# An adjacency sum with an eight-expert feed-forward: a deeper ring of gathered rows, and checks moved behind the copies of block sums

**Profiler page.** One profiled execution on the slowest core, in us unless ns is written; L12 is line 12 of the kernel. 1 busy time (PEld: TensorE's weight loads), 2 busy tenths in 40 slices (PEclk: granted clock), 3 DMA queues, 4 the chain that ended last, 5 costly groups with the idle time before them and its releaser, 6 DMA issues.

```text
span 467.4 us, 8767 instructions
## 1 busy us (share of the span) xinstructions
PE 431.2 (92%) x2555; PEld 314.6 (67%) x2556; DVE 232.6 (50%) x929; ACT 184.8 (40%) x373; POOL 129.2 (28%) x238
## 2 busy tenths in 40 slices
PE   7999994998999998899987999999999999999990
PEld 5333442444444353689976987988989898898980
DVE  4789593944828668494555332333232333323230
ACT  4577948447266667033113921212222121212210
POOL 3547230201002010421332232424233342424330
PEclk9899997999999999999998999999999999999996
DMA  8999797277675758989444536464554646464500
GB/s 320 403 415 400 293 364 323 58 293 304 255 287 179 298 245 233 416 303 389 161 108 138 209 118 192 143 207 129 186 153 168 181 148 213 129 202 138 184 14 7
DMA packets 24525, 104.08 MB, mean 223 GB/s; under 512 B 6272, under 2 KB 8374, under 8 KB 18856
## 3 DMA queue, kind: packets, MB, share of 16 engines
q1 hardware_dynamic: 20232, 93.10, 55.0%
q0 software_dynamic: 4256, 10.49, 6.9%
HBM read 97.63 MB, written 7.53 MB: 225 GB/s over the span
## 4 chain that ended last, share of the span: by engine, by line
PE 74%; DMA 8%; DVE 8%; issue 6%; ACT 1%; POOL 1%; POOLq 0%; DVEq 0%; SPq 0%; ACTq 0%
PE p_agg L815 30%; PE p_y L1012 18%; PE p_agg L999 17%; DMA x_sb<-x_rows,row_in 7%; PE p_y L856 3%; PE p_T L902 3%; PE p_T L856 2%; DMA arena<-adj 1%; DVE x_sb L1421 1%; DVE reuse L1412 1%; DVE reuse L1432 1%; ACT arena L655 1%; DVE reuse L1427 1%; DVE reuse L1088 1%; PE p_S L880 0%
## 5 line engine op out<-in xcount | busy, mean ns | idle before, releaser
L815 PE MATMUL p_agg<-arena 128*128 128x512 bf16 (+1 forms) x728 | 158.9, 374 | 7.0 <-issue 3.9
L815 PEld LDWEIGHTS p_agg<-arena 128*128 128x128 f16 x728 | 68.1, 96 | 88.7 <-issue 12.8
L999 PEld LDWEIGHTS p_agg<-x_sb,arena 128*128 128x128 f32 x1024 | 119.4, 192 | 1.9 <-ACT x_sb L769 0.3
L1012 PE MATMUL p_y<-arena,reuse 128*128 x496 | 119.2, 384 | 0.7 <-DVE reuse L1412 0.7
L999 PE MATMUL p_agg<-x_sb,arena 128*128 128x128 f32 x1024 | 119.6, 275 | 0.0
L655 ACT ACTIVATE arena<-arena 128x1536 bf16<-128x1536 uint16 (+3 forms) x52 | 82.5, 1586 | 47.3 <-DMA arena<-adj 46.4
L1012 PEld LDWEIGHTS p_y<-arena,reuse 128*128 128x128 f32 x496 | 90.6, 193 | 10.7 <-issue 0.8
L548 POOL DMA_INDIRECT x_sb<-x_rows,row_in x33 | 35.0, 1059 | 146.1 <-DVE reuse L1432 144.1
L1412 DVE TENSOR_SCALAR reuse<-p_agg,b_now 128x128 f32<-128x128 f32 x128 | 36.0, 345 | 72.5 <-PE p_agg L999 72.5
L762 ACT ACTIVATE reuse<-p_agg,b_now 128x128 f32<-128x128 f32 x128 | 36.4, 367 | 90.1 <-PE p_agg L999 90.1
L1427 DVE TENSOR_TENSOR reuse<-p_y,x_sb 128x256 f32<-128x256 f32 x31 | 13.2, 425 | 73.7 <-PE p_y L1012 73.7
(11 more groups left out here) (155 smaller groups left out, 298.8 us busy)
## 6 DMA issues: line engine op xcount, KB each, us to landing
arena<-w_exp SPq DMA_DIRECT2D x33, 1024.0 KB, 5.2
arena<-adj SPq DMA_DIRECT2D x10, 1792.0 KB, 7.5
arena<-adj SPq DMA_DIRECT2D x10, 1536.0 KB, 11.2
arena<-w_exp SPq DMA_DIRECT2D x2, 3072.0 KB, 13.4
arena<-adj SPq DMA_DIRECT2D x6, 768.0 KB, 15.0
x_rows<-rows POOLq DMA_DIRECT2D x13, 258.0 KB, 3.2
arena<-adj SPq DMA_DIRECT2D x2, 1664.0 KB, 8.4
x_sb<-x SPq DMA_DIRECT2D x3, 768.0 KB, 16.6
```

Source lines behind the costliest of these rows:

```text
L815: last = nc.tensor.matmul(p_agg[b % 2][:, f, 0:WIDTHS[b]], parts[:, k, part, f * P:(f + 1) * P], adj_half[u][:, :, k - k0, :, 1], start=k ...
L999: last = nc.tensor.matmul(p_hT[:, j, :], w1_ring[slot][:, f * HID + j * P:f * HID + (j + 1) * P], fxT[:, f, :], start=f == 0, stop=f == DK ...
L1012: last = nc.tensor.matmul(p_y[:, 0:D], hT_sb[slot][:, j, :], arena[:, bass.ds(at + j * D, D)], start=j == 0, stop=j == HB - 1)
```

**Old kernel.**

| what | value |
|---|---|
| time, median of 3 runs (lowest, highest) | 472.67 us (471.61, 472.95) |
| time of the profiled execution, its span | 469.15 us, 467.4 us |
| busy in the span: TensorE matmul, VectorE, ScalarE, GpSimd | 431.2 (92%), 232.6 (50%), 184.8 (40%), 129.2 us (28%) |
| granted TensorE clock, mean; in 68 to 80 us | 0.977; 0.74 |
| mean busy share of the DMA engines, 0 to 68, 68 to 80, 80 to 200 us | 0.94, 0.94, 0.68 |
| TensorE waits in 80 to 215 us, none of them for something the profile shows | 3 at projections, 2.8 us; 2 at sums, 2.8 us |
| gather of 241.22 us: on the chain from its issue | 5.82 us |
| end of TensorE's last matmul to the end | about 11.5 us |

**Reference program.**

```python
# x (3327, 256), adj (3327, 3327) of zeros and ones, f32
x = x + adj @ (layernorm(x) @ W) + b           # 8 heads of 32 columns, side by side
y = layernorm(x)
logits = y @ Wg + bg;  s = softmax(logits)     # 8 experts
e = argmax(s)                                  # top 1
x = x + s[e] * (relu(y @ W1[e] + b1[e]) @ W2[e] + b2[e])
```

**Patch.**

- Six row buffers `got` and six columns `row_in` instead of three; the room comes from the activations `hT_sb`, which have two buffers instead of three.
- A gather goes out four tiles ahead, before the scatter of the present tile, and without waiting for that tile to be finished.
- The loops over tiles take six tiles a turn (tiles 9 to 26); tiles 27 to 32 stand behind conditions (before: three tiles a turn, tiles 9 to 29, and 30 to 32 behind conditions). Loads of first-layer weights for tiles beyond the used ones are left out under the same conditions.
- ScalarE's checks of unit 5 come after the copy of block 1 instead of around the normalization of rows 1; each projection comes one step later.
- The gate's columns are stored in DRAM expert by expert and spread by two transfers instead of four, and the load of unit 5 is issued before the wait for that store.
- VectorE's decision 12 comes before router 0 instead of after its first two dots.

```diff
-        gate_rows = nc.dram_tensor("gate_rows", (DK, E, P), F32, kind="Internal").ap()
+        gate_rows = nc.dram_tensor("gate_rows", (1, E * D), F32, kind="Internal").ap()
...
-        hT_sb = [cut2.take(HID).rearrange("p (j t) -> p j t", t=P) for _ in range(FFN_RING)]
+        hT_sb = [cut2.take(HID).rearrange("p (j t) -> p j t", t=P) for _ in range(2)]
+        got += [cut2.take(ROW) for _ in range(ROW_RING - FFN_RING)]
...
-            sp.dma_start(gate_rows.rearrange("k e p -> e k p"), gateT[:, :, :]).then_inc(s_gatew, 16)
+            sp.dma_start(gate_rows.rearrange("a (e d) -> (a e) d", d=D), gateT.rearrange("e k p -> e (k p)")).then_inc(s_gatew, 16)
+            load_unit(5)
             sp.wait_ge(s_gatew, 16)
-            halves = (gate_low, gate_high)
-            for h in range(2):
-                for k in range(DK):
-                    sp.dma_start(halves[h][:, :, k * P:(k + 1) * P],
-                                 gate_rows[k:k + 1, h * E // 2:(h + 1) * E // 2, :].to_broadcast([P, E // 2, P])).then_inc(s_gate[h], 16)
+            for h, half in enumerate((gate_low, gate_high)):
+                sp.dma_start(half.rearrange("p e d -> p (e d)"),
+                             gate_rows[:, h * E // 2 * D:(h + 1) * E // 2 * D].to_broadcast([P, E // 2 * D])).then_inc(s_gate[h], 16)
...
-            def turn(i, k, slot):
-                pool.wait_ge(s_got[slot], 16 * k + 16)
-                stage_row_in(i + FFN_RING, slot)
-                stage_row_out(i, k, slot)
-                pool.wait_ge(s_done, i + 1)
-                gather(i + FFN_RING, slot)
-                scatter(i, slot)
-                pick_columns(i + FFN_RING, slot)
...
+            def turn(n, ahead, k=None):
+                for m in ahead:
+                    stage_row_in(m, k)
+                    gather(m, k)
+                stage_row_out(n, k)
+                scatter(n, k)
+                pick_columns(tile_no(n + FFN_RING, k), n % FFN_RING)
+
+            for n in range(EARLY_SLOTS):
+                ahead = [n + ROWS_AHEAD]
+                if n + ROWS_AHEAD == EARLY_SLOTS:
+                    ahead = []
+                if n + ROWS_AHEAD == EARLY_SLOTS + 1:
                     for slot in range(2):
                         pool.wait_ge(s_stored[slot], 16 * ((CHUNKS + 1 - slot) // 2))
                     pool.wait_ge(s_scored[1], 16)
                     pool.wait_ge(s_table, 2)
-                turn(i, i // FFN_RING, i % FFN_RING)
-            with pool.Fori(EARLY_SLOTS // FFN_RING, SLOT_TILES // FFN_RING - 1) as k:
-                for u in range(FFN_RING):
-                    turn(k * FFN_RING + u, k, u)
+                    ahead = [EARLY_SLOTS, EARLY_SLOTS + 1]
+                turn(n, ahead)
+            with pool.Fori(0, SURE_TURNS) as k:
+                for n in range(EARLY_SLOTS, EARLY_SLOTS + ROW_RING):
+                    turn(n, [n + ROWS_AHEAD], k)
...
             for i in range(CHECKS):
                 check(4, i)
             normalize_x2(0)
-            check(5, 0)
-            check(5, 1)
             normalize_x2(1)
-            check(5, 2)
-            check(5, 3)
             for b in range(1, BLOCKS - 1):
 
                 u = LAST_UNIT[b] + 1
                 keep_aggregate(b)
+                if b == 1:
+                    for i in range(CHECKS):
+                        check(5, i)
...
-                    if u == LAST_UNIT[b] + 1 and at == 3:
+                    if u == LAST_UNIT[b] + 1 and at == 4:
                         project(2 * b)
-                    if u == LAST_UNIT[b] + 1 and at == (6 if b < BLOCKS - 3 else 8):
+                    if u == LAST_UNIT[b] + 1 and at == (7 if b < BLOCKS - 3 else 8):
                         project(2 * b + 1)
...
-            with pe.Fori(EARLY_SLOTS // FFN_RING, SLOT_TILES // FFN_RING - 1) as r:
-                for u in range(FFN_RING):
-                    tile(r * FFN_RING + u, r, u, True, True)
+            with pe.Fori(0, SURE_TURNS) as k:
+                for n in range(EARLY_SLOTS, EARLY_SLOTS + ROW_RING):
+                    tile(n, k, True, True)
             used = used_tiles(pe)
-            for i in range(SLOT_TILES - FFN_RING, SLOT_TILES):
+            for i in range(SURE, SLOT_TILES):
                 with pe.If(used > i):
-                    tile(i, i // FFN_RING, i % FFN_RING, i + 1 < SLOT_TILES, i + 2 < SLOT_TILES)
+                    tile(i, None, i + 1 < SLOT_TILES, i + 2 < SLOT_TILES)
...
             finish_shifts(1)
+            decide(12)
             dve.wait_ge(s_small, SMALL)
-            router(0, 0, 2)
-            decide(12)
-            router(0, 2, DOTS)
+            router(0, 0, DOTS)
```

More of the change, by code:

```diff
@@ L52 @@
 FFN_RING = 3
+ROW_RING = 2 * FFN_RING
+ROWS_AHEAD = 4
 EXPERT_WORDS = DK * HID + HB * D
@@ L115 @@
 assert SLOT_TILES % FFN_RING == 0 and EARLY_SLOTS % FFN_RING == 0
+assert SURE <= TILES + 1 and SLOT_TILES - SURE <= ROW_RING
 assert EARLY_K * P - E * (P - 1) > (EARLY_SLOTS - 1) * P
@@ L359, in build @@
         s_clear = sem("gather_buffers_cleared")
-        s_got = [sem(f"rows_gathered{i}") for i in range(FFN_RING)]
+        s_got = [sem(f"rows_gathered{i}") for i in range(ROW_RING)]
         s_rownow = sem("tile_row_numbers_copied")
@@ L453, in load_output_weights @@
                              w_exp[e0:e1, :, W1_WORDS:EXPERT_WORDS].rearrange("e p w -> p e w")).then_inc(s_w2[n], 16)
-            for u in range(5, CHUNKS):
+            for u in range(6, CHUNKS):
                 load_unit(u)
@@ L476, in _ @@
             sp.wait_ge(s_expert, 2)
-            with sp.Fori(EARLY_SLOTS // FFN_RING, SLOT_TILES // FFN_RING) as k:
-                for u in range(FFN_RING):
-                    sp.wait_ge(s_h, k * FFN_RING + u - FFN_RING + 1)
-                    load_hidden_weights(k * FFN_RING + u, u)
-            for u in range(FFN_RING):
-                sp.wait_ge(s_w1[u], 16 * (SLOT_TILES // FFN_RING))
+            with sp.Fori(0, SURE_TURNS) as k:
+                for n in range(EARLY_SLOTS, EARLY_SLOTS + ROW_RING):
+                    sp.wait_ge(s_h, k * ROW_RING + (n - FFN_RING + 1))
+                    load_hidden_weights(k * ROW_RING + n, n % FFN_RING)
+            sp.wait_ge(s_table, 2)
+            used = used_tiles(sp)
+            for i in range(SURE, SLOT_TILES):
+                if i - FFN_RING <= SURE:
+                    sp.wait_ge(s_h, i - FFN_RING + 1)
+                    load_hidden_weights(i, i % FFN_RING)
+                else:
+                    with sp.If(used > i - FFN_RING - 1):
+                        sp.wait_ge(s_h, i - FFN_RING + 1)
+                        load_hidden_weights(i, i % FFN_RING)
+                        sp.wait_ge(s_w1[i % FFN_RING], 16 * (i // FFN_RING + 1))
+            for i in range(SURE + FFN_RING + 1 - FFN_RING, SURE + FFN_RING + 1):
+                sp.wait_ge(s_w1[i % FFN_RING], 16 * (i // FFN_RING + 1))
         @block.gpsimd
@@ L543, in _, with gather @@
             pool.memset(score_out[:, :, 1], 0.0).then_inc(s_score, 1)
-            def gather(i, slot):
+            def gather(n, k=None):
+                i, buf = tile_no(n, k), n % ROW_RING
                 pool.wait_ge(s_rownow, i + 1)
                 pool.nop(nofuse=True)
[L547 to L550, removed]
+                rows_known = EARLY_K * P if n < EARLY_SLOTS else NPAD
+                pool.indirect_dma_start(got[buf], None, x2_rows[0:rows_known, :],
+                                        bass.IndirectOffsetOnAxis(ap=row_in[:, buf:buf + 1], axis=0),
+                                        bounds_check=min(rows_known, N) - 1, oob_is_err=False).then_inc(s_got[buf], 16)
             def pick_columns(i, slot):
@@ L555, in pick_columns, with stage_row_out, stage_row_in, scatter @@
                 pool.tensor_copy(b1_now[:, slot, :], b1_sb[:, bass.ds(expert, 1), :].rearrange("p e j -> p (e j)")).then_inc(s_now, 1)
[L557 to L566, removed]
-                pool.wait_ge(s_done, i + 1)
+            def stage_row_out(n, k=None):
+                slot = n % FFN_RING
+                if n >= FFN_RING:
+                    pool.wait_ge(s_out[slot], laps(n, k))
+                    pool.nop(nofuse=True)
+                pool.tensor_copy(row_out[:, slot:slot + 1], slot_row[:, bass.ds(tile_no(n, k), 1)]).then_inc(s_pool, 1)
+            def stage_row_in(n, k=None):
+                buf = n % ROW_RING
+                if n >= ROW_RING:
+                    pool.wait_ge(s_got[buf], landings(n - ROW_RING, k))
+                    pool.nop(nofuse=True)
+                pool.tensor_copy(row_in[:, buf:buf + 1], slot_row[:, bass.ds(tile_no(n, k), 1)]).then_inc(s_rownow, 1)
+            def scatter(n, k=None):
+                slot = n % FFN_RING
+                pool.wait_ge(s_pool, tile_no(n, k) + (CONSTANTS + 1))
+                pool.wait_ge(s_done, tile_no(n, k) + 1)
                 pool.nop(nofuse=True)
@@ L580, in _ @@
                     for i in range(FFN_RING):
```

(114 more changed lines are left out.)

46 lines of the change are left out of this document (25 added, 21 removed).

**After the run.** Run time went down by 3.3%.

The changed kernel takes 455.46 us (452.94 to 459.18) against 472.48 us (471.61 to 472.95) before: 17.0 us faster by the medians. The ratio of the two is 0.967, 95% interval 0.960 to 0.973, so 3.3% faster. One execution of the kernel before, beside the last two experiments, took 1552 us and is left out of their ratios.

A forecast was written before the change was run, and what follows sets the result against it. TensorE was taken to bound the kernel almost everywhere (busy 92% of the span). Gains of 6.5 + 2.5 + 4.5 + 3 = 16.5 us, less 2.5 us, gave a forecast of 458.7 us, range 453 to 466.

The forecast's parts named there:

- The kernel is bound by TensorE, and only its idle stretches count: Whole kernel: TensorE is busy for 92% of the span, so only removing its idle stretches gains time.
- The early wait: Before block 1's first projection: copying before unit 5's checks saves 5 + 1.5 = 6.5 us; 2 us of waiting stay.
- The clock's 1.5 us: At block 1's first projection, 3.47 us instead of 1.97 at granted clock 0.74: 1.5 us counted as gain.
- Three later projections: Three projections after block 1's first wait 2.8 us together; one step more (0.93 us) hides 2.5 us.
- Tile 5's stall: Feed-forward: late rows idle TensorE 3.39 us, then a slow output half; a gather four tiles ahead gains 4.5 us.
- The loop: Loop over tiles: gathers land just before use, waiting tiles take 7.59 us against 7.28; 3 us gain over 22 tiles.
- Two activation buffers and three more conditional tiles: Second stage: two buffers cost nothing; three more conditional tiles count among the costs for which 2.5 us are taken off.
- The other side: Longer bodies and branches cost 0.7 us per tile, the early wait moves to the flags: about 475 us; slower 0.04.
- 2.5 us off for longer bodies and later decisions on VectorE: Deduction of 2.5 us for three more conditional tiles, longer loop bodies and later VectorE decisions, where TensorE already waits.

The follow-up runs named there:

- the last two experiments: The changed kernel once more, unedited (454.17 us), and the kernel before with ScalarE's order and the second stage's edits together (457.29 us).

**Why the prediction was right, and where terms of it missed.**

The main cause, measured: the kernel became 17.0 us faster by the medians (3.3% by the ratio) because TensorE's two kinds of avoidable idle time went. Rows are now gathered before they are needed: the second stage's edits alone took 9.5 us off (462.4 us, ratio 0.979). And the copy of a finished block no longer stands behind checks whose data have not come: that edit alone took 6.1 us off (465.8 us, ratio 0.987). The two together gave 14.9 us.

- *The kernel is bound by TensorE, and only its idle stretches count.* Right, but for the clock: slow stretches behind some waits cost 1.5 to 2.3 us each. The matmul busy time hardly shows what was gained. In 300 to 440 us it was 139.22 of 140 us before and 139.85 after, a difference of 0.6, but TensorE ran 939 matmuls there before and 958 after, 2% more. The Trainium skill ("Trainium Kernel Development and Optimization", Performance Expectations) calls matmul busy time a bad metric for how close a kernel is to its limit, because matmuls are pipelined, and names the busy share of weight loads as one of two good ones. The trace agrees: the weight loads' busy time in that window rose from 125.63 to 128.46 us, 2%, as did the pace of the tiles (7.46 us from one hidden sum to the next before, 7.31 after).
- *The early wait: 5 us of idle time and 1.5 us of slow clock, 6.5 us, with 2 us left at the flags.* The mechanism was right: with ScalarE's order changed alone, the wait of 6.88 us before the projection went, one of 2.98 us at the flags came, and 6.1 us were gained by the medians. The clock's 1.5 us were not: in that kernel's profile the slow stretch only moved behind the flags (a projection of 3.41 us instead of 1.89), and in the changed kernel behind another wait. Its profile shows 3.9 us of waiting gone and the second stage starting 3.6 us earlier, so that the size came out so near is in part luck. Two things bind at the flags. With the order changed alone, the checks stood 1.81 us for unit 5's data; in the changed kernel, which issues that load earlier, they ran without a wait for data and TensorE still stood 1.65 us, for the checks' own work.
- *Three later projections: 2.5 of their 2.8 us of waits go.* The waits fell to 0.8 us, so 2.0. One step of 0.93 us covers 2.3 of them, not 2.5 (the waits were 1.42, 0.69 and 0.72 us). The later step alone is not shown to do it: with the later steps kept and the load of unit 5 put back behind the gate's spread, 1.8 us of these waits were left.
- *Tile 5's stall, 4.5 us.* Too small: the tiles before the second table gave 6.3 us, 5.2 of them at tile 5 itself and the rest in smaller waits beside it. Putting the gathers back behind the finished tile, with all else as changed, brought back a stall of 3.26 us and a second of 2.72, and cost 10 to 11 us in the whole.
- *The loop, 3 us over 22 tiles.* The size was right, 3.3 us. The same run with late gathers had 7.50 us per tile in six-tile loops, and 7.28 in the last tiles, whose rows were there. So late rows cost the loop its time, and longer turns did not help while rows were late. With early rows, fewer turns may add to the gain: four fewer at 0.25 us are an estimated 1 us of the 3.3, which no run separates.
- *Two activation buffers and three more conditional tiles.* No cost is to be seen: tiles 27 to 30 take 7.28 us each.
- *The other side: longer bodies cost 0.7 us per tile, and the early wait only moves, 475 us.* It did not come. A tile takes 7.28 us and 0.25 more once per turn, and of the early wait less than half moved to the flags.
- *2.5 us off for longer bodies and later decisions on VectorE.* The amount was fair, the cause was wrong. I had read the gate's edit as harmless. Unit 5's load was put ahead of the gate's spread (the transfers that bring the gate's columns to all partitions) in the same queue; the spread then took 12.6 and 14.2 us to land where it took 3.9 and 6.9 with the old order, VectorE stood 5.9 us for it, and its late decision held TensorE for 4.2 us before unit 6 (2.3 us in another execution), followed in the first case by 20 sums in 6.94 us instead of 4.69. The Trainium skill ("DMA: Bandwidth & Descriptors", Queues, rings and completion order) says that on each DMA engine the descriptors of one issuing queue are consumed in ring order. By that, a small transfer issued behind 3.25 MB waits for most of it, and the trace agrees with its 12.6 to 14.2 us.
- What the stall costs the whole kernel stays open, between 0 and about 2 us. Moving the spread forward again removed it, but projections waited 1 us more; the time was 454.2 us against 455.5 and 454.2 in two measurements of the changed kernel (the ratios to the kernel before: 0.962, 0.967 and 0.963). I had expected 3 to 5 us. The profiles show that much only against one execution: near 186 us, at the last wait of the first stage, the kernel without the stall was 4.0 us ahead of the first profile of the changed kernel, whose stall was 4.2 us, and 0.7 ahead of the second, whose stall was 2.3. Behind that wait its clock was low, which cost it 1.7 us, as in the second profile and not in the first.

In sum, the terms were 16.5 us less 2.5, and 17.0 came: the second stage gave 9.5 where 7.5 were predicted, the first 7.5 where 9 were, less the 2.5 set against the whole change. The two main edits together gave 14.9 us (15.6 by their single measurements); for the rest, 1.7 us by the spans and 3.1 by the medians are left, and the intervals are too wide to say more. The earlier decision 12 and the gate's spread in two parts were not tried alone; TensorE's two waits at sums late in the first stage were 2.8 us before and 3.2 after.

**What to carry to other kernels.**

Read for each idle stretch of the bound engine which instruction's place in another engine's program order made it, and move that instruction ahead of work whose data come late; what remains is the true wait for the data. Give gathered rows enough buffers that their issue needs no result of the present tile: the gain is seen in the distance between tiles, not in the busy share. Before a large load is put ahead of a small transfer in one queue, ask who waits for the small one.

**What the runs showed of the hardware.**

- After a wait TensorE's clock fell in some cases and not in others of almost the same length. A wait of 2.65 us was followed by four sums in 1.87 us instead of 1.07 (the kernel with both main edits), one of 3.27 us by 20 sums in 7.38 us (late gathers, first stage). In the second stage of that same run a wait of 3.26 us was followed by an output half in 1.89 us, full speed, while in the kernel before 3.39 us were followed by 3.54 us.
- Shorter waits did so too. Near 190 us, at the same place of the program in all eight profiles, a wait of 1.91 to 2.14 us was followed by a projection of 3.2 to 3.6 us instead of 1.89 in four of them (granted clock 0.91 in 185 to 205 us), and one of 1.38 to 2.41 us by full speed in the other four (1.00). The next stage then started 1.7 us later or not.
- A turn of the loop over tiles costs about 0.25 us: the one tile in six that crosses it takes 7.52 to 7.56 us instead of 7.28.
- With late gathers, the gather of tile 5 took 5.7 us from its issue to its use (238.35 to 244.07) where those in the loop took about 2.9. In the kernel before it was the same (5.82, gather at 241.22), and there a store of scores (238.89) and loads of experts' weights (1 MB each, from 240.03) went out beside it; the DMA engines were busy for 0.83 of 240 to 248 us, against 0.51 of 300 to 316. Which of these slowed it was not tried.
